# Two attention layers and a mixture of experts: one unrolled schedule of 32 attention steps over both layers, with the row norms batch by batch beside the steps

### What does this kernel compute?

```python
def attn_1(x):                       # 16 query heads, 4 key heads of 128, rotary embedding
    h = rmsnorm(x, ln_weight)
    q, k, v = h @ Wq.T + bq, h @ Wk.T + bk, h @ Wv.T + bv
    q, k = rope(q), rope(k)
    return causal_attention(q, k, v) @ Wo.T

def ffn_2(x):                        # 32 query heads, 8 key heads of 64, no rotary embedding
    h = x + causal_attention(rmsnorm(x, ln1) @ (Wq, Wk, Wv)) @ wo
    return h + moe(rmsnorm(h, ln2))  # 8 experts of 1024, the best 2 for each row

x = x + layernorm(attn_1(layernorm(x)))
x = x + layernorm(ffn_2(layernorm(x)))
```

### Which lines change?

The two runs of the step table become one list of 32 steps, `EVENTS`, that each engine walks through in Python: no hardware loop is left in the attention part, and all addresses and semaphore counts are constants. The projections of the second layer's first step stand beside the first layer's last step, as for any other step, and the first layer's last values and output products stand in the second layer's first step. Tiles that only one layer uses lie over each other in an order that lets the second layer's be written as the first's come free.

The norm is computed for one batch (4 row tiles) at a time. Only batch 0's input norm stands ahead of the first step. The other three batches' input norms stand in three of the four steps of the batch before; the middle ones (add the layer's normalised output to x, then norm again) stand in the steps 12 to 14 for batch 0 and in later groups of the second layer for the rest. VectorE takes the statistics and scales the rows, GpSimd works out the factors with a power and one Newton step in place of ScalarE's square root, TensorE transposes a batch's rows in two halves through `x_bank`, and ScalarE and VectorE drain each half. The rows' split transposes are kept for two batches in place of four. x is loaded in four parts, the first ahead of the weights, and VectorE rather than GpSimd clears the accumulator.

```diff
+FIRST = B * G
+STEPS = 2 * B * G
+HEAD_DIM = (D1, D2)
+UNITS = tuple(QROWS // d * QT for d in HEAD_DIM)
+GROUP = tuple(n // QTILES for n in UNITS)
...
+OWN = (
+    {0: [("project", 3, 0)], 1: [("split_o", 0, -1)], 2: [("project", T_V, 0)],
+     3: [("split_o", 1, -1), ("values", 2, -1)], 4: [("split_o", 2, -1)], 5: [("project", T_K, 1)],
+     6: [("turn_v", 0, 0), ("split_o", 3, -1)], 7: [("project", 0, 1), ("values", 3, -1)], 9: [("project", 1, 1)],
+     10: [("output", 0, -1)], 11: [("values", 0, 0)], 12: [("output", 1, -1)], 14: [("project", 2, 1)],
+     15: [("values", 1, 0)]},
+    {0: [("project", 3, 0)], 2: [("project", T_V, 0)], 3: [("split_o", 0, -1)],
+     5: [("turn_v", 0, 0), ("split_o", 1, -1)], 6: [("split_o", 2, -1)], 7: [("split_o", 3, -1), ("values", 3, -1)],
+     9: [("project", T_K, 1)], 11: [("output", 0, -1)], 14: [("output", 1, -1)],
+     15: [("values", 0, 0)], 17: [("project", 0, 1)], 21: [("project", 1, 1)], 23: [("values", 1, 0)],
+     26: [("project", 2, 1)], 31: [("values", 2, 0)]},
+)
+JOIN = {3: [("split_o", 0, -1), ("values", 2, -1)]}
+NORM_INPUT = (("norm_stats", 0, 8), ("norm_gather", 0, 9), ("norm_scale", 0, 9), ("norm_rows", 1, 8),
+              ("rows", 2, 4, 0), ("rows", 2, 8, 1))
+NORM_MIDDLE = (("add_stats", 0, 3), ("add_gather", 0, 4), ("add_scale", 0, 4), ("add_norm", 0, 6), ("add_rows", 0, 8),
+               ("norm_stats", 1, 1), ("norm_gather", 1, 2), ("norm_scale", 1, 2), ("norm_rows", 1, 6),
+               ("rows", 2, 4, 0), ("rows", 2, 8, 1), ("keep_rows", 2, 11))
+NORM_MIDDLE_B = (("add_stats", 0, 6), ("add_gather", 0, 7), ("add_scale", 0, 7), ("add_norm", 0, 10),
+                 ("add_rows", 0, 16), ("norm_stats", 1, 5), ("norm_gather", 1, 6), ("norm_scale", 1, 6),
+                 ("norm_rows", 1, 12), ("rows", 2, 5, 0), ("rows", 2, 19, 1), ("keep_rows", 2, 23))
+def schedule():
+    found = {}
+    for step in range(STEPS + 1):
+        table = dict(OWN[layer(step)])
+        if step == FIRST:
+            table.update(JOIN)
+        for u, events in table.items():
+            for kind, which, d in events:
+                of = step + d
+                if 0 <= of < STEPS and (step < STEPS or d < 0):
+                    found.setdefault(start_of(step) + u, []).append((kind, which, of))
+    for b in range(B):
+        beside = [(NORM_INPUT, b - 1)] if b else []
+        beside.append((NORM_MIDDLE, B - 1) if b == 0 else (NORM_MIDDLE_B, B + b - 1))
+        for table, window in beside:
+            for kind, g, u, *which in table:
+                found.setdefault(start_of(G * window + g) + u, []).append(
+                    (kind, which[0] if which else 0, (b, window >= B - 1)))
+    return found
...
+        q_hl[1] = sb("q_hl1", [P, 2, S], F32R, stack=second)
+        k_hi[1] = sb("k_hi_odd", [P, 2, S], F32R, stack=second)
+        k_lo[1] = sb("k_lo_odd", [P, 2, S], F32R, stack=second)
+        k_hi[0] = sb("k_hi_even", [P, 2, S], F32R, stack=second)
+        k_lo[0] = sb("k_lo_even", [P, 2, S], F32R, stack=second)
+        q_hl[0] = sb("q_hl0", [P, 2, S], F32R, stack=second)
+        q_hl[2] = sb("q_hl2", [P, 2, S], F32R, stack=second)
+        q_hl[3] = sb("q_hl3", [P, 2, S], F32R, stack=second)
+        second.close()
         both.close()
...
-        def steps(eng, slot, ph):
-            def step(s, parity, of, upto=ph.units):
-                for u in range(upto):
-                    slot(s, parity, u, of)
-            step(0, 0, (0, 1))
-            with eng.Fori(0, (STEPS - 2) // 2) as pair:
-                step(2 * pair + 1, 1, (-1, 0, 1))
-                step(2 * pair + 2, 0, (-1, 0, 1))
-            step(STEPS - 1, 1, (-1, 0))
-            step(STEPS, 0, (-1,), max(u for u, ev in ph.slots.items() if any(e[2] == -1 for e in ev)) + 1)
...
+            def load_w(step):
+                w_dram = (wa_in, wb_in)[layer(step)]
+                g = step % G
+                sp.dma_start(w_qkv[:, :, :], w_dram[g * H:(g + 1) * H, :].rearrange("(k p) n -> p k n", p=P))\
...
-            def load_w(ph, s):
-                sp.dma_start(w_qkv[:, :, :], ph.w_dram[bass.ds((s % G) * H, H), :]
-                             .rearrange("(k p) n -> p k n", p=P)).then_inc(ph.sems["w_loaded"], 16)
-            def load_wo(ph, s):
-                sp.dma_start(w_o[:, :, :], ph.o_dram[bass.ds((s % G) * QROWS, QROWS), :]
-                             .rearrange("(k p) n -> p k n", p=P)).then_inc(ph.sems["wo_loaded"], 16)
+            for b in range(1, B):
+                sp.dma_start(x[:, tiles_of(b), :], x_v[:, tiles_of(b), :]).then_inc(x_loaded[b], 16)
+            load_wo(0)
+            cleared_rows = slot_rows.rearrange("(p r) h -> p (r h)", p=P)
+            for step in range(1, STEPS):
+                sp.wait_ge(w_ready, PROJ * step)
+                load_w(step)
+                if step >= 2:
+                    sp.wait_ge(wo_ready, QTILES * (step - 1))
+                    load_wo(step - 1)
...
+            def inverse_root(out_, of, eps, name):
+                sum_, t = newton[:, 0, :], newton[:, 1, :]
+                link(pool.tensor_scalar(sum_, of, eps, None, ALU.add))
+                link(pool.tensor_tensor(out_, sum_, power[:, :], ALU.pow))
+                link(pool.tensor_tensor(t, out_, out_, ALU.mult))
+                link(pool.tensor_tensor(t, t, sum_, ALU.mult))
+                link(pool.tensor_scalar(t, t, -0.5, 1.5, ALU.mult, ALU.add))
+                link(pool.tensor_tensor(out_, out_, t, ALU.mult))
...
+            def norm_scale(key):
+                b, middle = key
+                at = tiles_of(b)
+                mean, var = mv[:, at, 0], mv[:, at, 1]
+                pool.wait_ge(norm_gathered, NORM_NUMBER[key] + 1)
+                inverse_root(inv1[:, at], var, LN_EPS, "first")
+                t = newton[:, 3, :]
+                link(pool.tensor_tensor(t, inv1[:, at], inv1[:, at], ALU.mult))
+                link(pool.tensor_tensor(t, t, var, ALU.mult))
+                inverse_root(scale[:, at], t, RMS_B_EPS if middle else RMS_A_EPS, "second")
+                link(pool.tensor_tensor(scale[:, at], scale[:, at], inv1[:, at], ALU.mult))
+                if middle:
+                    link(minus_mean_times(keep_shift[:, at], mean, inv1[:, at]))
+                minus_mean_times(shift[:, at], mean, scale[:, at]).then_inc(norm_scaled, 1)
+                pool.wait_ge(norm_scaled, NORM_NUMBER[key] + 1)
...
+            for n in range(LAST_SLOT):
+                for kind, which, of in EVENTS.get(n, []):
+                    if kind == "project" and which != T_V:
+                        take_projected(of, which)
+                    elif kind == "split_o":
+                        split_wo(of, which)
+                    elif kind == "norm_scale":
+                        norm_scale(of)
+                    elif kind == "add_scale":
+                        b, at = of[0], tiles_of(of[0])
+                        pool.wait_ge(add_gathered, b + 1)
+                        inverse_root(add_scale[:, at], mv[:, at, 1], LN_EPS, "add")
+                        minus_mean_times(add_shift[:, at], mv[:, at, 0], add_scale[:, at]).then_inc(add_scaled, 1)
+                        pool.wait_ge(add_scaled, b + 1)
+                    elif kind == "add_rows":
+                        at = tiles_of(of[0])
+                        pool.wait_ge(add_normed, of[0] + 1)
...
-            def turn_rows(norm):
-                for b in range(B):
-                    pe.wait_ge(rows_ready, B * norm + b + 1)
-                    for k in range(KT):
-                        for i in range(QT):
-                            mm = pe.transpose(bank[KT * b + k][:, i * P:(i + 1) * P],
-                                              htok[:, QT * b + i, k * P:(k + 1) * P], identity[:, :])
-                        mm.then_inc(rows_turned, 1)
-                pe.wait_ge(hT_ready, B * KT * (norm + 1))
...
+            def turn_rows(k, key):
+                number = X_NUMBER["rows", k, key]
+                pe.wait_ge(rows_ready, NORM_NUMBER[key] + 1)
+                if number:
+                    pe.wait_ge(x_bank_empty, number)
+                for i in range(QT):
+                    mm = pe.transpose(x_bank[:, i * P:(i + 1) * P], htok[:, i, k * P:(k + 1) * P], identity[:, :])
+                mm.then_inc(rows_turned, 1)
...
+            for n in range(LAST_SLOT):
+                if n < ALL_UNITS:
+                    scores(n)
+                if 0 <= n - LAG < ALL_UNITS:
+                    turn(n - LAG)
+                for kind, which, of in EVENTS.get(n, []):
+                    if kind == "project":
+                        project(of, which)
+                    elif kind == "turn_v":
+                        turn_v(of)
+                    elif kind == "values":
+                        values(of, which)
+                    elif kind == "output":
+                        output(of, which)
+                    elif kind == "rows":
```

(219 more changed lines are left out.)

970 lines of the change are left out of this document (409 added, 561 removed).

### Where does the old version spend its time?

How to read it: one execution, slowest core, us unless ns; L and a number is a source line. 1 busy time by engine, 2 the same in 40 slices (tenths; PEclk the granted TensorE clock), 3 DMA queues, 4 the chain that set the end, 5 groups by cost and what they waited for, 6 DMA issues and landing times.

```text
span 2187.0 us, 42601 instructions
## 1 busy us (share of the span) xinstructions
PE 1854.1 (85%) x12142; PEld 1478.9 (68%) x12142; DVE 1709.9 (78%) x3811; ACT 1251.1 (57%) x3537; POOL 1185.4 (54%) x1230
## 2 busy tenths in 40 slices
PE   4899989989999369999999999999842999999980
PEld 3676666666666247776777776767641999999980
DVE  6878878887886688778778788877551989898975
ACT  3655655555555257777777777777611555555540
POOL 4423433433331167767777677777107766666655
PEclk8999999999999789999999999999965999999995
DMA  5100100100010100000100000000005455545523
GB/s 197 39 25 24 48 24 24 38 33 24 24 48 10 39 15 26 26 25 25 43 31 24 25 24 25 24 25 24 11 21 204 174 201 201 197 177 186 184 78 112
DMA packets 83733, 148.25 MB, mean 68 GB/s; under 512 B 4640, under 2 KB 60448, under 8 KB 83232
## 3 DMA queue, kind: packets, MB, share of 16 engines
q1 hardware_dynamic: 80544, 138.71, 18.2%
q0 software_dynamic: 3072, 8.39, 1.2%
HBM read 128.74 MB, written 18.35 MB: 67 GB/s over the span
## 4 chain that ended last, share of the span: by engine, by line
PE 40%; issue 21%; DVE 18%; POOL 10%; ACT 7%; DMA 4%; POOLq 0%; ACTq 0%; SPq 0%; DVEq 0%
PE bank L693 6%; PE bank L668 5%; PE bank L678 5%; DVE gated_lo L1333 4%; DVE w_lo L1317 3%; DMA w_qkv<-wa_in_dram 3%; POOL w_lo L539 3%; POOL times_cos L492 3%; PE bank L785 3%; PE bank L787 3%; PE bank L786 3%; ACT probs L906 2%; PE bank L637 2%; PE bank L638 2%; PE bank L639 2%
## 5 line engine op out<-in xcount | busy, mean ns | idle before, releaser
L906 ACT ACTIVATE probs<-bank,negmax 128x128 f32<-128x128 f32 (+3 forms) x768 | 413.4, 538 | 236.8 <-DVE negmax L1113 224.9
L1125 DVE TENSOR_SCALAR probs<-probs,rinv 128x128 f32<-128x128 f32 (+3 forms) x768 | 491.1, 639 | 0.1
L1113 DVE TENSOR_REDUCE negmax<-bank 128x1 f32<-128x128 f32 (+3 forms) x768 | 364.3, 475 | 142.4 <-PE bank L670 141.1
L917 ACT ACTIVATE probsT<-bank 128x128 f32<-128x128 f32 (+3 forms) x768 | 343.5, 448 | 222.3 <-PE bank L678 207.3
L678 PE MATMUL bank<-identity,probs 128*128 128x128 f32 x1920 | 342.4, 277 | 43.2 <-ACT probsT L917 33.8
L492 POOL TENSOR_TENSOR times_cos<-projected,cosT 128x512 f32<-128x512 f32 x80 | 113.1, 1414 | 341.6 <-ACT projected L889 341.6
L678 PEld LDWEIGHTS bank<-identity,probs 128*128 128x128 f32 x1920 | 207.1, 141 | 100.2 <-issue 46.5
L507 POOL TENSOR_TENSOR q_hl<-projected,ones 64x512 fp32r<-64x512 f32 x126 | 135.6, 1076 | 160.1 <-ACT projected L891 114.4
L539 POOL TENSOR_TENSOR w_lo<-w_qkv,w_hi 128x256 fp32r<-128x256 f32 x200 | 166.0, 830 | 102.1 <-ACT w_hi L864 84.5
L785 PE MATMUL bank<-slot_hi,w_hi 128*128 128x256 f32 x736 | 211.0, 287 | 2.0 <-DVE slot_lo L1308 2.0
L786 PE MATMUL bank<-slot_lo,w_hi 128*128 128x256 f32 x736 | 209.3, 284 | 0.0
(11 more groups left out here) (164 smaller groups left out, 5116.2 us busy)
## 6 DMA issues: line engine op xcount, KB each, us to landing
w_even<-w_in_dram SPq DMA_DIRECT2D x36, 1024.0 KB, 6.9
w_odd<-w_in_dram SPq DMA_DIRECT2D x33, 1024.0 KB, 7.0
w_qkv<-wa_in_dram SPq DMA_DIRECT2D x17, 768.0 KB, 4.3
w_qkv<-wb_in_dram SPq DMA_DIRECT2D x17, 768.0 KB, 4.3
w_o<-oa_in_dram SPq DMA_DIRECT2D x16, 512.0 KB, 3.3
w_o<-ob_in_dram SPq DMA_DIRECT2D x16, 512.0 KB, 3.4
slot_tok<-slot_rows SPq DMA_DIRECT2D x23, 256.0 KB, 9.4
slot_results<-result SPq DMA_DIRECT2D x23, 256.0 KB, 2.2
```

Of the source, the lines that this page charges most:

```text
L906: act.activation(probs[:, i, 0:w], score_bank[u % N_SCORE][:, 0:w], ACT.Exp, bias=negmax[:, i:i + 1], accum_out=rowsum[:, i:i + 1])\
L917: act.activation(probsT[:, j % 2, i, 0:q + 1, q * P:(q + 1) * P], turn_bank[u % N_TURN][:, 0:(q + 1) * P].rearrange("p (k n) -> p k n", n= ...
L1113: dve.tensor_reduce(negmax[:, i:i + 1], score_bank[u % N_SCORE][:, 0:(Q_ORDER[u % QT] + 1) * P], AX_X, ALU.max, negate=True).then_inc(c["m ...
L1125: dve.tensor_scalar(probs[:, i, 0:w], probs[:, i, 0:w], rinv[:, i:i + 1], None, ALU.mult)\
```

### How fast was the old version?

| what | us |
|---|---|
| median of 3 executions | 2188.31 (2186.09 to 2189.37) |
| span of the profiled execution | 2187.0 |
| TensorE matmul busy | 1854.1 (85%) |
| VectorE busy | 1709.9 (78%) |
| ScalarE busy | 1251.1 (57%) |
| GpSimd busy | 1185.4 (54%) |

### What did the forecast say?

TensorE sets the pace in the steps, so gains lie where it starves: -10 at the start, -60 between layers, +34 for norms inside steps, sum -36; 2188 becomes 2152 us, range 2112 to 2180, chance 0.88 faster.

### Did it help?

Slower: a run takes 3.9% more time than it did.

The changed kernel takes 2271.45 us (median of 4, 2266.73 to 2273.59), the kernel before 2187.2 us in the same comparison: a ratio of 1.0387 (95% interval 1.0368 to 1.0406), 84 us slower.

A forecast was written before the change was run, and what follows sets the result against it.

The forecast's parts named there:

- the price of the norms inside the steps: Seven batches' rows transposed inside steps, sharing one bank with the projections: 34 us come back.
- the two holes: Where TensorE starves, ahead of the first layer and between the two: 10 us and 60 us to win.
- the shorter start: Ahead of the first layer: most row scalings, splits and statistics leave the path, GpSimd's chain takes part back; 10 us won.
- the passage between the layers: Between the layers: TensorE's work at full clock fills 40 of 100 us, so 60 us go.
- 15 of transposes: Inside steps, seven batches: 8 transposes of at most 276 ns a batch, 2.2 us each batch, 15 us in all.
- 19 of waits for the one PSUM bank: First layer: two transposes neighbouring projections in each of four steps, 2.4 us a wait, 19 us; the second layer's are spaced.
- its slow case: GpSimd's small chains and other queues' added work exceed six units of slack: 3 us every step, 96 us, about 2248 us.
- code without loops: In the steps, where TensorE sets the pace with loop ends inside its busy stretch: unrolling alone gains nothing.

### Why was the prediction wrong?

**The main cause of the slowdown was not in the prediction at all: the order in which the weights are loaded.** The forecast was 36 us faster; the kernel is 84 us slower, 2271.45 us against 2187.2. In the changed program the queue of loads asks for each step's output weights one step earlier than it did. That load waits for the one buffer of output weights, and the next projection weights stand behind it in the same queue, so that ScalarE, which splits them, stood waiting for 7.0 us a time where it had stood for 1.1. Put back in the changed kernel, this order alone brought it from 2271.45 to 2199.7 us; carried alone into the kernel before, it made that 67 us slower, 2254.14 against 2186.77. The prediction went through compute engines, banks and norms and took the loads to be as they were, a cost of nothing without a reason; the indices of two waits in the load queue's loop were in the change. It is the larger of the two errors: of the 120 us between forecast and result, 72 are the load order, and nearly all the rest is the price of the norms inside the steps, forecast at 34 us and measured at some 81.

**Why a late load costs time on the engine that sets the pace.** Between 100 and 700 us ScalarE stood 84.0 us at weight splits waiting for loads, against 13.9 in the kernel before, and TensorE's transposes waited 46.0 us for the probabilities that ScalarE turns behind those splits, against 9.3. With the old order put back these two were 16.5 and 12.0 us. At one such split ScalarE was idle for 7 us until the load landed; the split began at 289.12 us, the turned probabilities behind it at 289.44. The Trainium skill, "TensorE: Matmul & The Clock Gate" (section "Architectural detail: the array is 16× 32×32, not 1× 128×128"), calls ScalarE's queue strictly first in, first out. The trace agrees: nothing behind the split began before it.

**A part of the loss is slower matmuls.** TensorE's granted clock is a mean over its two levels of 2.4 and 1.2 GHz. With the new load order alone in the kernel before, TensorE's first layer holds the same 3203 matmuls; they were busy for 624.93 us in place of 602.20 at a granted clock of 0.94 in place of 0.98, 23 of the 59 us that this layer grew. In the changed kernel, putting the order back took 61 us off the first layer, 13 of them in the busy time of the same 3257 matmuls (647.53 to 634.93 us, clock 0.91 to 0.93). As the ends of matmuls are modelled, these are estimates.

**Right: what is won at the two holes.** The forecast gave 10 us to the shorter start, and the first unit came 9 us earlier (38.5 against 47.5 us). It gave 60 us to the passage between the layers. The gap from the last unit of the first to the first of the second fell from 80.8 to 2.7 us; the first layer's last step, which now holds the second's first projections, grew by 7 (31.2 to 38.0 us, 165 to 189 matmuls), and the second layer's first step, which now carries the first's tail, by 10 (42.9 to 52.9 us). That is 61 us net.

**Mis-sized: what the norms cost inside the steps.** The forecast was 34 us, 15 of transposes and 19 of waits for the one PSUM bank that transposes and projections share. With the load order put back the first layer still took 59 us more than before and the second 39; without the 7 and the 10 that moved there from the passage, 52 and 29, together 81 us.

- The step that holds the transposes came out near the forecast, 50.8 us against some 42.2, 8.6 us more where the forecast had 7. TensorE waited 6.6 us in it for the low part of the rows, and doing the first half of a batch's transposes one unit earlier, away from the projection behind it, took some 15 us off the kernel (2183.62 against 2199.7). In the step looked at, more than half of that gain is the busy time of the same 218 matmuls, 43.09 to 41.28 us, at a granted clock of 0.93 in place of 0.90: with fewer waits the matmuls around them ran faster too, and the forecast had every matmul at its price in the undisturbed steps.
- What was left out is that the steps of statistics and scaling also grow: from the second step on, such a step in the first layer took 43.9 to 47.9 us. In all an input norm cost 13 us a batch, shown by leaving three of them out (2160.41 us, 39 less), where the forecast had about 7.
- In the step where GpSimd works out the factors for batch 0 between the layers, TensorE waited 6.2 us for ScalarE, and ScalarE 8.1 us for a weight load. GpSimd's chain of factors ended there at 636.12 us, the weight split behind it at 637.73, and the load that this split releases went out at 637.76; that a shorter chain would bring the load forward is read from this order, not tried.
- In the second layer GpSimd's chain of 19 small operations, 7.4 us long, stood ahead of the last split of the output weights, and TensorE's output product waited 3.6 us for that split, three times. Moving the chain behind the split gave 4 to 6 us back in all (2193.97 us), as most of the wait turned up again in the softmax. The forecast had named this chain, but only in its slow case, at 3 us for every step. The rest of the second layer's 29 us is not separated.

**Nearly right: code without loops is worth nothing by itself.** In the first layer steps without a norm took 41.1 to 43.1 us in the unrolled program against 41.6 to 43.3 in the loop. In the second they took 50.3 or 50.4 us where the loop's two steps took some 48.7 and 51.0, half a microsecond more on the mean; no run separates why.

**The account** of the 84 us, by these runs: 9 and 61 won at the holes, about 81 lost inside the steps, nearly all of it in steps with norm work, 72 lost to the load order; that is 83. The single terms come from one profiled execution each and hold to a few us.

### What carries over to other kernels?

When a schedule is rewritten, compare the order of the load queue with the old one index by index: here a load that waited for a buffer held back the loads behind it in its queue, and the price showed on the engines that met the late data. Work that is moved beside a loop can cost more than its own time on the pacing engine: here 81 us where the transposes alone were put at 15. Its parts stood ahead of operations that the next units needed, so count a wait for every step it touches, and place it away from the other users of its bank. Count a wait of TensorE at more than its length where the granted clock falls with it. The hole between the layers was worth what its idle time, with the work in it counted at full clock, had said: 60 us forecast, 61 measured.

### What did the runs show of the hardware that was not expected?

In these runs a power on GpSimd took far longer than the arithmetic around it. One chain of the norm's factors in the changed kernel with the old load order, all tiles of 128 x 4 (start, length):

```profile
823.71 0.33 POOL L494 TENSOR_SCALAR newton<-mv 128x4 f32<-128x4 f32 x1
824.12 1.21 POOL L495 TENSOR_TENSOR inv<-newton,power 128x4 f32<-128x4 f32 x1
825.41 0.20 POOL L496 TENSOR_TENSOR newton<-inv 128x4 f32<-128x4 f32 x1
...
831.19 0.72 POOL L546 TENSOR_TENSOR wo_lo<-w_o,wo_hi 128x256 fp32r<-128x256 f32 x1
```

The power took 1.21 us (the chain's second one 1.04) and a product 0.20, with 0.08 to 0.09 us between dependent operations, so 19 of them held GpSimd from 823.71 to 831.11 us.
